# Two inputs of a routed-experts and attention kernel laid out by partition in memory, and the later expert weights moved to the sync queue

## The chip, the cores and the metric

The kernel runs on one core of one Trainium2 chip. The metric is the device time of one execution in microseconds. The kernel before took 671.89 us (median of three runs, 670.65 to 672.1). The engines are named as in the profile: PE is TensorE (PEld its weight loads), DVE is VectorE, ACT is ScalarE, POOL is GpSimd, SP is SyncE, which here only issues transfers. SPq and ACTq are the sequencers of SP and ACT when they issue a transfer. MB is 2^20 bytes in the text below.

## The reference: what is computed

```python
x = L0_attn_x                                   # 4 x 1024 x 128, fp32: 4096 tokens
x = x + 0.5 * ffn(layernorm(x), expert_sel, keys, values)
x = x + attention(layernorm(x), Wq, bq, Wk, bk, Wv, bv)     # causal, one head of 128, per sequence
x = x + 0.5 * ffn(layernorm(x), expert_sel, keys, values)

# ffn: 64 experts of size 128, each token goes to the 4 with the largest logits
sel = sigmoid(xf @ expert_sel.T);  sel_val, sel_idx = top_k(sel, 4)
h = einsum('nd,kde->nke', xf, keys)             # keys 64 x 128 x 128
out = einsum('nke,kev->nv', relu(h) * gates, values)        # values 64 x 128 x 128
```

`keys` and `values` are 4 MB each, `x` and the result 2 MB each. Everything is fp32.

## The kernel before, in words

The 4096 tokens are 32 tiles of 128, in two halves of 16 tiles (`HT = 16`). Four routes run one after another: routes 0 and 1 are the first expert layer on half 0 and half 1, routes 2 and 3 the last one; attention of each half lies between. A route normalises its tiles, makes logits, picks four experts for each token, and writes the normalised rows sorted by expert into a buffer in memory (`sorted_in_0`, `sorted_in_1`). An expert stage (`experts(r)`) then reads it back in groups of four tiles of 128 rows (tile `xin`, 256 KB a group), turns each tile on PE (L790), multiplies with the expert's keys (L803) and values (L814), and stores to `sorted_out`. The results are gathered by token by POOL (L574) and added by DVE (L1697).

Each engine runs its own hand-written program; the order of the work on an engine is the order in which the code is written, and semaphores tie them. What matters for this change is the first 110 us.

- **SP** (`def _(sp)`) issues, in this order: four loads of `x` (half 0, L406, 256 KB each), two of the nine fills of `sorted_in_0` with zeros (L422, 1 MB each), six small loads of attention weights (L410 to L413, into `w_in`, a part of tile `work`), the other seven fills, four loads of `x` (half 1), `load_experts(sp, 0)` and `load_experts(sp, 1)` (L379 keys, L380 values; a quarter of the experts each, 1 MB and 1 MB), and the eight fills of `sorted_in_1`. Then it waits in `scatter_done(0)` for all block scatters of half 0 (semaphores `x_sent`) and issues the first `xin` loads (L448). All these transfers stand in one queue (q1 in the profile).
- **POOL** issues the 32 block scatters of half 0 (`scatter_blocks`, L543, two for each of 16 tiles, from a ring of five tiles `x_block`), and then the 64 scatters of half 1 (`scatter(1)`, L557). They are in another queue (q0).
- **ACT** copies the rows of each block out of PSUM into the ring (`rows_out`, L1159). For tile `t` from 5 on it first waits until both scatters of tile `t - 5` have landed (`x_sent`). After the last tile it issues `load_experts(act, 2)` and `load_experts(act, 3)` in its own queue (q10), then the gates' exponentials, then `weights_out` (L1023, L1025).
- **PE** in `route_blocks` multiplies selection matrices and rows (L741, L749, L758), then route 1, then `turn_weights` (L613, three transposes of the attention weights), then `experts(0)`, whose first instruction waits for `xin_loaded[0]`, `vals_loaded[0]` and the ranks. At the start it also turns `expert_sel` (`turn_sel`, L607), which ACT copies out (`sel_out`, L1019) before the first logits.
- **DVE** makes the selection matrices and positions, and in `experts(r)` copies each group's keys into `wk` (L1722); it waits for `keys_loaded[i]` at the groups 2, 6 and 10 of route 0, and PE for `vals_loaded[i]` at the groups 4, 8 and 12.

At the end SP stores eight pieces of the result (L488, `store_out`).

Of the kernel before, what the change touches and what calls it, by code (L numbers as in the profile page):

```python
# [20 lines left out]
def moe_attention_macaron_kernel(nc, x, Wq, bq, Wk, bk, Wv, bv, expert_sel, keys, values, out):  # L21
# [5 lines left out]
    B, S, D = x.shape  # L27
    E = keys.shape[0]
# [7 lines left out]
    BT = S // P  # L36
# [29 lines left out]
    PARTS = 4  # L66
    EP = E // PARTS
# [7 lines left out]
    x_t = x.rearrange("b (t p) d -> p (b t) d", p=P)  # L75
    out_t = out.rearrange("b (t p) d -> p (b t) d", p=P)

    ctx = ExitStack()
    with ctx:
# [62 lines left out]
        w_in = Pm[:, 0, 0:4 * D].rearrange("p (j d) -> p j d", j=4)  # L142
# [135 lines left out]
        sel_turned = sem("sel_turned")  # L278
        sel_ready = sem("sel_ready")
        w_turned = sem("w_turned")  # L280
        w_ready = sem("w_ready")
# [95 lines left out]
        def load_experts(eng, i):  # L377
            es = slice(i * EP, (i + 1) * EP)
            eng.dma_start(keys_sb[:, es, :], keys[es].rearrange("k d e -> d k e")).then_inc(keys_loaded[i], 16)  # L379
            eng.dma_start(vals_sb[:, es, :], values[es].rearrange("k e v -> e k v")).then_inc(vals_loaded[i], 16)  # L380
# [23 lines left out]
        def _(sp):  # L404
# [3 lines left out]
            def load_weights():  # L408
                for j, w in enumerate((Wq, Wk, Wv)):
                    sp.dma_start(w_in[:, j, :], w).then_inc(w_loaded, 16)  # L410
# [8 lines left out]
            for h in range(HALVES):  # L419
# [6 lines left out]
                if h == 0:  # L426
# [3 lines left out]
                    load_experts(sp, 1)  # L430
# [172 lines left out]
        def _(pe):  # L603

            def turn_sel():
                pe.wait_ge(sel_loaded, 16)
                nc.tensor.transpose(bank67[:, 0, 0:E], w_in[0:E, 3, :], ident[0:E, 0:E]).then_inc(sel_turned, 1)  # L607

            def turn_weights():
                pe.wait_ge(w_loaded, 16 * 6)  # L610
                pe.wait_ge(owner_ready, 2)
                for j in range(3):
                    last = nc.tensor.transpose(bank67[:, 0, j * P:(j + 1) * P], w_in[:, j, :], ident[:, :])  # L613
                last.then_inc(w_turned, 1)

# [64 lines left out]
            def route_blocks():  # L680
                pe.wait_ge(const_ready, 18)
                route_turn(0, 0)
                turn_sel()
                pe.wait_ge(sel_ready, 1)
# [77 lines left out]
            def rank_first(k):  # L762
                if k == 2:
                    pe.wait_ge(w_ready, 1)
# [130 lines left out]
            def attend(pair):  # L895

                base = ATT_BASE[pair]

# [97 lines left out]
            turn_weights()  # L996
# [15 lines left out]
        def _(act):  # L1012
            nc.scalar.preload_act_table_set("natural_log_exp_and_others")
            act.dma_start(w_in[0:E, 3, :], expert_sel).then_inc(sel_loaded, 16)
            act.wait_ge(eps_ready, 1)

            def sel_out():
                act.wait_ge(sel_turned, 1)
                nc.scalar.copy(wT[:, 3, 0:E], bank67[:, 0, 0:E]).then_inc(sel_ready, 1)  # L1019
# [914 lines left out]
```

## Time and profile before

| what | value |
|---|---|
| median of three runs | 671.89 us (670.65 to 672.1) |
| profiled execution: its own time / its span | 670.72 us / 669.0 us |
| PE busy | 565.0 us (84%) |
| DVE, ACT, POOL busy | 386.4 us (58%), 365.6 us (55%), 425.6 us (64%) |
| mean granted clock of PE | 0.933 |
| chain that ended last, by engine | PE 54%, POOL 12%, DVE 11%, DMA 8%, issue 8%, ACT 5% |
| moved by DMA | 138.67 MB as the profile counts, mean 207 GB/s |
| q1 (SP), q0 (POOL), q10 (ACT), share of 16 DMA engines' span | 43.8%, 18.4%, 2.4% |
| packets: under 512 B, under 2 KB, under 8 KB, all | 12160, 56256, 93632, 95866 |

The span runs from the first to the last instruction, and 1.72 us of the execution's own time lie outside it. The share of an engine says little by itself here, since the stages have different limits. The chain of waits is the view that says which work could not have been later without moving the end. In 40 slices of 16.7 us the DMA engines are busy for nine tenths in each of the first six slices but the first, and for two tenths or less in the middle, where attention runs.

### The profile page before, as it was taken

How to read it: one execution, taken by the hardware profiler on the slowest of the kernel's cores; microseconds unless marked ns; L12 is line 12 of the kernel's file. 1: busy time of each engine (PE TensorE's matmuls, PEld its weight loads, DVE VectorE, ACT ScalarE, POOL GpSimd, SP SyncE). 2: the span in 40 equal slices, each digit the busy share in tenths (PEclk: the TensorE clock that was granted, in tenths of full speed). 3: DMA queues.
4: the chain of work that ended last, by engine and by line, in shares of the span. 5: the costliest groups of instructions: out<-in, count | busy, mean ns of one | idle time of the engine just before them, and what ended most of it. 6: DMA issues, size and time to landing. Idle time of an engine off the chain costs nothing.

```text
span 669.0 us, 15676 instructions
## 1 busy us (share of the span) xinstructions
PE 565.0 (84%) x4261; PEld 505.2 (76%) x4262; DVE 386.4 (58%) x1843; ACT 365.6 (55%) x750; POOL 425.6 (64%) x462
## 2 busy tenths in 40 slices
PE   2699818999989999488885599878999999999696
PEld 2699608998989998256663367666998989999596
DVE  7777642337723554555668835677467362655762
ACT  5286314776767666455562545554765556766400
POOL 3065667777027777777763777773777736777762
PEclk9999857999999999699995889987999999999989
DMA  8999997888768886222211111115887667998794
GB/s 310 388 334 408 329 320 231 280 275 265 230 227 277 280 267 210 83 52 55 53 44 32 44 51 54 55 52 177 276 269 222 195 200 226 279 273 263 208 356 142
DMA packets 95866, 138.67 MB, mean 207 GB/s; under 512 B 12160, under 2 KB 56256, under 8 KB 93632
## 3 DMA queue, kind: packets, MB, share of 16 engines
q1 hardware_dynamic: 77424, 94.65, 43.8%
q0 software_dynamic: 15616, 38.04, 18.4%
q10 hardware_dynamic: 2768, 5.28, 2.4%
q8 instruction: 28, 0.46, 0.3%
q14 instruction: 30, 0.25, 0.1%
HBM read 65.31 MB, written 72.61 MB: 206 GB/s over the span
## 4 chain that ended last, share of the span: by engine, by line
PE 54%; POOL 12%; DVE 11%; DMA 8%; issue 8%; ACT 5%; ACTq 0%; SPq 0%; DVEq 0%; POOLq 0%
PE bank L803 13%; PE bank L814 12%; POOL yg L574 11%; PE bank L790 6%; PE bank L891 4%; DMA sorted_out<-yout 4%; PE bank L966 3%; PE bank L943 3%; DVE res L1697 3%; PE bank L758 2%; PE bank L636 2%; PE bank L956 2%; DMA xin<-sorted_in 2%; DVE stats L1311 1%; DMA sorted_in<-yg,work 1%
## 5 line engine op out<-in xcount | busy, mean ns | idle before, releaser
L574 POOL DMA_INDIRECT yg<-sorted_out,pos x192 | 184.6, 961 | 99.0 <-issue 99.0
L557 POOL DMA_INDIRECT sorted_in<-xln,pos x192 | 187.6, 977 | 80.0 <-issue 57.2
L1722 DVE COPY wk<-keys_sb 128x128 f32 x528 | 89.8, 250 | 119.6 <-PE bank L803 103.8
L803 PE MATMUL bank<-sxT,wk 128*128 128x128 f32 x1056 | 143.3, 280 | 7.2 <-ACT sxT L1168 6.1
L814 PE MATMUL bank<-vals_sb,hT 128*128 x1056 | 140.1, 276 | 0.0
L803 PEld LDWEIGHTS bank<-sxT,wk 128*128 128x128 f32 x1056 | 130.8, 195 | 10.0 <-ACT sxT L1168 7.7
L814 PEld LDWEIGHTS bank<-vals_sb,hT 128*128 128x128 f32 x1056 | 128.8, 192 | 0.7 <-issue 0.2
L1182 ACT COPY yout<-bank 128x512 f32<-128x512 f32 x132 | 77.4, 586 | 51.0 <-PE bank L814 32.6
L1174 ACT ACTIVATE hT<-bank 128x512 f32<-128x512 f32 x132 | 79.1, 599 | 39.3 <-PE bank L803 39.1
L790 PE MATMUL bank<-ident,xin 128*128 128x128 f32 x528 | 82.3, 280 | 19.3 <-DMA xin<-sorted_in 18.2
L1168 ACT COPY sxT<-bank 128x512 f32<-128x512 f32 x132 | 77.8, 590 | 33.2 <-PE bank L790 33.0
L790 PEld LDWEIGHTS bank<-ident,xin 128*128 128x128 f32 x528 | 63.3, 145 | 23.6 <-issue 16.9
L1697 DVE SCALAR_TENSOR_TENSOR res<-yg,gate,res (+1 forms) x192 | 53.2, 348 | 46.7 <-DMA yg<-sorted_out,pos 46.7
L543 POOL DMA_INDIRECT sorted_in<-yg,work x32 | 32.6, 1018 | 45.2 <-ACT yg L1159 38.0
L624 PE MATMUL bank<-ident,xln 128*128 128x128 f32 x96 | 19.5, 341 | 32.6 <-ACT xln L1036 22.4
L624 PEld LDWEIGHTS bank<-ident,xln 128*128 128x128 f32 x96 | 13.7, 176 | 35.4 <-ACT xln L1036 25.4
L943 PE MATMUL bank<-work 128*128 128x512 f32 (+3 forms) x96 | 36.5, 491 | 3.4 <-DVE xin L1790 1.8
L966 PE MATMUL bank<-xin,work 128*128 128x128 f32 x288 | 37.2, 276 | 0.0
L1252 ACT COPY work<-bank 128x128 f32<-128x128 f32 (+7 forms) x32 | 20.3, 636 | 29.5 <-PE bank L956 29.5
L966 PEld LDWEIGHTS bank<-xin,work 128*128 128x128 f32 x288 | 34.5, 192 | 0.0
L1036 ACT ACTIVATE xln<-res,shift,rstd 128x128 f32<-128x128 f32 x76 | 31.4, 486 | 5.4 <-DVE shift L1315 5.4
L1828 DVE TENSOR_REDUCE nmax<-bank 128x1 f32<-128x128 f32 (+7 forms) x32 | 24.1, 754 | 11.6 <-PE bank L946 11.5
(228 smaller groups left out, 758.5 us busy)
## 6 DMA issues: line engine op xcount, KB each, us to landing
xin<-sorted_in SPq DMA_DIRECT2D x132, 256.0 KB
sorted_out<-yout SPq DMA_DIRECT2D x128, 256.0 KB
sorted_in<-work SPq DMA_DIRECT2D x17, 1024.0 KB, 13.2
sorted_in<-xln,pos POOLq DMA_INDIRECT x192, 2.2
yg<-sorted_out,pos POOLq DMA_INDIRECT x192
res<-in_L_attn_x_dram SPq DMA_DIRECT2D x8, 256.0 KB, 6.3
out_dram<-res SPq DMA_DIRECT2D x8, 256.0 KB, 3.8
sorted_out<-yout ACTq DMA_DIRECT2D x4, 256.0 KB
```

The source lines that it names most:

```text
L557: nc.gpsimd.indirect_dma_start(out=Xs[h], out_offset=bass.IndirectOffsetOnAxis(ap=pos[:, t, k:k + 1], axis=0), in_=xln[:, t, :], in_offset ...
L574: nc.gpsimd.indirect_dma_start(out=yg[:, m % YR, k, :], out_offset=None, in_=Ys[h], in_offset=bass.IndirectOffsetOnAxis(ap=pos[:, h * HT + ...
L790: last = nc.tensor.transpose(bank01[:, s, q * P:(q + 1) * P], xin[:, u, q, :], ident[:, :])
L803: last = nc.tensor.matmul(bank23[:, s, q * P:(q + 1) * P], wk[:, u, q, :], sxT[:, s, q * P:(q + 1) * P], start=True, stop=True)
L814: last = nc.tensor.matmul(bank45[:, s, q * D:(q + 1) * D], hT[:, s, q * P:(q + 1) * P], vals_sb[:, bass.ds(e, 1), :].rearrange("p o d -> p ...
L943: last = nc.tensor.matmul(score_bank[j % 2][:, c, 0:n], QT[:, row, i * P:(i + 1) * P], KT[:, row, c * 512:c * 512 + n], start=True, stop=n ...
L966: last = nc.tensor.matmul(bank23[:, j % 2, 0:D], PT[:, j % 2, n * P:(n + 1) * P], V[:, row, n, :], start=(n == 0), stop=(n == i))
L1168: nc.scalar.copy(sxT[:, u % 2, :], bank01[:, u % 2, :]).then_inc(sxT_ready, 1)
L1174: nc.scalar.activation(hT[:, (u + 1) % 2, :], bank23[:, (u + 1) % 2, :], ACT.Relu).then_inc(h_ready, 1)
L1182: nc.scalar.copy(yout[:, u % 2, :, :].rearrange("p q d -> p (q d)"), bank45[:, u % 2, :]).then_inc(y_ready, 1)
L1697: ins = nc.vector.scalar_tensor_tensor(tile_of(res, at), row, gate[:, bass.ds(at, 1), k:k + 1].rearrange("p o d -> p (o d)"), tile_of(res, ...
L1722: last = nc.vector.tensor_copy(wk[:, s, q, :], keys_sb[:, bass.ds(e, 1), :].rearrange("p o d -> p (o d)"))
```

## The change

Three things change.

First, the arrays are given to the kernel in another order in memory. `x` and the result are now `[128, 4, 8, 128]` (partition, sequence, tile, feature) instead of `[4, 1024, 128]`, so that the four tiles of one load or store are one run of 2 KB for each partition instead of four runs of 512 B. `keys` and `values` are `[128, 64, 128]` (partition, expert, element) instead of `[64, 128, 128]`, so that the 16 experts of a part are one run of 8 KB for each partition instead of 16 runs of 512 B. `expert_sel`, `Wq`, `Wk` and `Wv` are given transposed. The host lays them out before the launch and turns the result back after it.

Second, since those four are already transposed in memory, they are loaded straight into `wT`. `turn_sel`, `turn_weights`, `sel_out` and the copy in `weights_out` are gone with their semaphores; PE waits for `sel_loaded` before the first logits and for `w_loaded` at the start of the first attention.

Third, `load_experts` for part 0 stays where it was on SP, and the parts 1, 2 and 3 are issued by SP after the fills of `sorted_in_1`; ACT issues none.

```diff
-    x_t = x.rearrange("b (t p) d -> p (b t) d", p=P)
-    out_t = out.rearrange("b (t p) d -> p (b t) d", p=P)
+    x_t = x.rearrange("p b t d -> p (b t) d")
+    out_t = out.rearrange("p b t d -> p (b t) d")
...
+    AHEAD = 1
...
         def load_experts(eng, i):
             es = slice(i * EP, (i + 1) * EP)
-            eng.dma_start(keys_sb[:, es, :], keys[es].rearrange("k d e -> d k e")).then_inc(keys_loaded[i], 16)
-            eng.dma_start(vals_sb[:, es, :], values[es].rearrange("k e v -> e k v")).then_inc(vals_loaded[i], 16)
+            eng.dma_start(keys_sb[:, es, :], keys[:, es, :]).then_inc(keys_loaded[i], 16)
+            eng.dma_start(vals_sb[:, es, :], values[:, es, :]).then_inc(vals_loaded[i], 16)
...
-                    sp.dma_start(w_in[:, j, :], w).then_inc(w_loaded, 16)
+                    sp.dma_start(wT[:, j, :], w).then_inc(w_loaded, 16)
...
                     for c in range(RC, NT // CH):
                         load_x(c)
                     load_experts(sp, 0)
-                    load_experts(sp, 1)
+                else:
+                    for i in range(AHEAD, PARTS):
+                        load_experts(sp, i)
...
             def route_blocks():
                 pe.wait_ge(const_ready, 18)
                 route_turn(0, 0)
-                turn_sel()
-                pe.wait_ge(sel_ready, 1)
+                pe.wait_ge(sel_loaded, 16)
                 route_logits(0, 0)
...
                 if k == 2:
-                    pe.wait_ge(w_ready, 1)
+                    pe.wait_ge(owner_ready, HALVES)
...
+                if pair == 0:
+                    pe.wait_ge(w_loaded, 16 * 6)
...
             route(1)
-            turn_weights()
             experts(0)
...
-            act.dma_start(w_in[0:E, 3, :], expert_sel).then_inc(sel_loaded, 16)
+            act.dma_start(wT[:, 3, 0:E], expert_sel).then_inc(sel_loaded, 16)
...
-                        sel_out()
                         copy_turned(0, 0, turned_place(0, 0))
...
-                for i in range(2, PARTS):
-                    load_experts(act, i)
                 gate_exps(0)
...
+def _laid_out(name, a):
+    if name == 'L0_attn_x':
+        return a.reshape(a.shape[0], -1, 128, a.shape[2]).transpose(2, 0, 1, 3)
+    if name in ('L0_ffn_keys', 'L0_ffn_values'):
+        return a.transpose(1, 0, 2)
+    return a.T
```

The biases also pass through the last line of `_laid_out`, which leaves an array of one dimension as it is.

What stands on SP between the last loads of `x` and the first `xin` load, before (line numbers of the kernel before; `x4` is four times):

```order
L406 DMA res<-in_L_attn_x_dram 128x4x128 x4
L379 DMA keys_sb<-in_L_ffn_keys_dram 128x16x128
L380 DMA vals_sb<-in_L_ffn_values_dram 128x16x128
L379 DMA keys_sb<-in_L_ffn_keys_dram 128x16x128
L380 DMA vals_sb<-in_L_ffn_values_dram 128x16x128
L422 DMA sorted_in<-work 128x2048 x8
L448 DMA xin<-sorted_in 128x4x128 [waits x_sent3,x_sent2,x_sent4,x_sent1,x_sent0]
```

and the same place of the changed kernel, whose line numbers are its own:

```order
L402 DMA res<-in_L_attn_x_dram 128x512 x4
L375 DMA keys_sb<-in_L_ffn_keys_dram 128x2048
L376 DMA vals_sb<-in_L_ffn_values_dram 128x2048
L418 DMA sorted_in<-work 128x2048 x8
L375 DMA keys_sb<-in_L_ffn_keys_dram 128x2048
L376 DMA vals_sb<-in_L_ffn_values_dram 128x2048
L375 DMA keys_sb<-in_L_ffn_keys_dram 128x2048
L376 DMA vals_sb<-in_L_ffn_values_dram 128x2048
L375 DMA keys_sb<-in_L_ffn_keys_dram 128x2048
L376 DMA vals_sb<-in_L_ffn_values_dram 128x2048
L446 DMA xin<-sorted_in 128x4x128 [waits x_sent3,x_sent2,x_sent4,x_sent1,x_sent0]
```

The fills of `sorted_in_1` (x8) now stand behind one part of the experts instead of two, and three parts stand between them and the first `xin` load in the same queue.

On ACT the end of the block stage, before:

```order
L1159 COPY yg<-bank 112x384 [waits x_sent0,x_mm]
L1159 COPY yg<-bank 112x384 [waits x_mm]
L379 DMA keys_sb<-in_L_ffn_keys_dram 128x16x128
L380 DMA vals_sb<-in_L_ffn_values_dram 128x16x128
L379 DMA keys_sb<-in_L_ffn_keys_dram 128x16x128
L380 DMA vals_sb<-in_L_ffn_values_dram 128x16x128
L1096 ACTIVATE ge<-top 128x64
L1096 ACTIVATE ge<-top 128x64 [waits top_ready]
L1023 ACTIVATE bq_s<-bq_c 128x1 [waits w_loaded]
L1025 COPY wT<-bank 128x384 [waits w_turned]
```

and now:

```order
L1137 COPY yg<-bank 112x384 [waits x_sent0,x_mm]
L1137 COPY yg<-bank 112x384 [waits x_mm]
L1077 ACTIVATE ge<-top 128x64
L1077 ACTIVATE ge<-top 128x64 [waits top_ready]
L1006 ACTIVATE bq_s<-bq_c 128x1 [waits w_loaded]
L1146 COPY sxT<-bank 128x512 [waits slots_turned] x2
```

The four issues and the copy out of PSUM are gone, and the rest has closed up.

## Rows read from the trace of the kernel before

**Rows 1.** The chain of waits, 60 to 125 us: start us, us, what.

```profile
83.37 7.38 DMA sorted_in<-yg,work
...
90.76 0.39 SPq L448
...
91.20 12.10 DMA xin<-sorted_in
...
103.34 1.11 PE bank L790 x4
```

**Rows 2.** Busy time by window: bounds, us, five engines, PEclk, DMA share, GB/s.

```profile
20.00:24.00 4.00, 3.56 (x24) 3.47 (x23) 2.99 (x20) 0.49 (x1) 0.00 (x0) 1.00 1.02 428
...
32.00:38.00 6.00, 6.00 (x46) 5.83 (x45) 4.64 (x21) 3.09 (x9) 2.08 (x2) 1.00 1.11 301
...
84.00:103.00 19.00, 2.48 (x9) 1.22 (x7) 7.70 (x42) 2.27 (x7) 11.90 (x13) 0.50 1.04 320
```

**Rows 3.** The timeline, all engines, 60 to 110 us.

```profile
79.89 6.40 ACTq L380 DMA_DIRECT2D vals_sb<-in_L_ffn_values_dram  x1
...
84.49 0.90 PE L613 MATMUL bank<-ident,work 128*128 128x128 f32 x3
...
94.23 0.46 ACT L1025 COPY wT<-bank 128x384 f32<-128x384 f32 x1
```

**Rows 4.** The chain of waits, 0 to 60 us, at the first logits.

```profile
11.34 0.31 PE bank L607
...
11.68 0.21 ACT wT L1019
11.89 0.49 ACT nT L1044
```

**Rows 5.** Line L406, issues 28 to 29 us: min/median/max ns, first and last start.

```profile
L406 SPq DMA_DIRECT2D res<-in_L_attn_x_dram x2: 1612/4629/7646, 20.4 to 28.1; - x2
...
DMA to landing us min/median/max: 7.4/10.8/14.2
```

**Rows 6.** Line L380, the issue at 39.5 us (values of part 1).

```profile
L380 SPq DMA_DIRECT2D vals_sb<-in_L_ffn_values_dram x1: 4082/4082/4082, 39.5 to 39.5; - x1
...
DMA to landing us min/median/max: 13.4/13.4/13.4
```

**Rows 7.** Line L422, the last two fills of half 1.

```profile
L422 SPq DMA_DIRECT2D sorted_in<-work x2: 812/908/1005, 51.9 to 52.7; - x2
...
DMA to landing us min/median/max: 26.6/28.7/30.8
```

**Rows 8.** Line L543, landings of those issued 41 to 48 us.

```profile
DMA to landing us min/median/max: 5.8/6.0/6.7
```

**Rows 9.** Line L543, landings of those issued 62 to 69 us.

```profile
DMA to landing us min/median/max: 10.2/12.7/12.8
```

**Rows 10.** Line L543, landings of those issued 76 to 82 us.

```profile
DMA to landing us min/median/max: 7.8/9.6/10.3
```

**Rows 11.** Line L543, all block scatters, with landings in us.

```profile
L543 POOL DMA_INDIRECT sorted_in<-yg,work x32: 939/945/3012, 35.6 to 83.4; - x32
...
DMA to landing us min/median/max: 5.8/8.4/13.6
```

**Rows 12.** Line L406, landings of the loads issued from 0.8 to 1.8 us.

```profile
DMA to landing us min/median/max: 2.9/3.3/5.0
```

**Rows 13.** The timeline, POOL from 160 us and SP from 130 us.

```profile
167.93 1.22 POOL L557 DMA_INDIRECT sorted_in<-xln,pos  x1 [0.30 <-issue]
...
187.44 7.08 SPq L448 DMA_DIRECT2D xin<-sorted_in  x7
```

**Rows 14.** The chain of waits, 140 to 200 us, at the first gather.

```profile
188.79 4.89 DMA sorted_out<-yout
...
195.36 1.04 POOL yg L574
```

**Rows 15.** Line L488, landings of the last four stores of the result.

```profile
DMA to landing us min/median/max: 2.3/2.3/6.0
```

More of the change, by code:

```diff
@@ L26, in moe_attention_macaron_kernel @@
     P = 128
-    B, S, D = x.shape
-    E = keys.shape[0]
+    B, BT, D = x.shape[1:]
+    S = BT * P
+    E = keys.shape[1]
     TOP = 4
@@ L35, in moe_attention_macaron_kernel @@
     RC = HT // CH
-    BT = S // P
     BC = BT // CH
@@ L141, in moe_attention_macaron_kernel @@
         V = xin[:, :, :, :].rearrange("p u q d -> p (u q) d").rearrange("p (a b) d -> p a b d", a=2)
-        w_in = Pm[:, 0, 0:4 * D].rearrange("p (j d) -> p j d", j=4)
         nmax = sb("nmax", [P, 2, 1])
@@ L277, in moe_attention_macaron_kernel @@
         sel_loaded = sem("sel_loaded")
[L278 to L281, printed above, removed]
         stats_ready = sem("stats_ready")
@@ L603, in _ @@
         def _(pe):
[L605 to L614, printed above, removed]
             def turn_chunk(idx, to, tile0):
@@ L1013, in _, with scale_bias @@
             nc.scalar.preload_act_table_set("natural_log_exp_and_others")
-            act.dma_start(w_in[0:E, 3, :], expert_sel).then_inc(sel_loaded, 16)
+            act.dma_start(wT[:, 3, 0:E], expert_sel).then_inc(sel_loaded, 16)
             act.wait_ge(eps_ready, 1)
-            def sel_out():
-                act.wait_ge(sel_turned, 1)
-                nc.scalar.copy(wT[:, 3, 0:E], bank67[:, 0, 0:E]).then_inc(sel_ready, 1)
-            def weights_out():
+            def scale_bias():
                 act.wait_ge(w_loaded, 16 * 6)
                 nc.scalar.mul(bq_s[:, :], bq_c[:, :], SCALE)
-                act.wait_ge(w_turned, 1)
-                nc.scalar.copy(wT[:, 0:3, :], bank67[:, 0, 0:3 * P].rearrange("p (j n) -> p j n", j=3)).then_inc(w_ready, 1)
             def inverse_spread(idx, c):
@@ L1274, in _ @@
             route_blocks()
-            weights_out()
+            scale_bias()
             experts(0)
@@ L1914 @@
         'L0_ffn_expert_sel', 'L0_ffn_keys', 'L0_ffn_values']
+_OUT_LAST = (1, 2, 0, 3)
+def _laid_out(name, a):
[4 more added lines that the diff above has]
+    return a.T
 def kernel(**inputs):
@@ L1925 @@
     for name in _INS:
-        a = _np.ascontiguousarray(inputs[name])
+        a = _np.ascontiguousarray(_laid_out(name, _np.asarray(inputs[name])))
         arrays[f"in_{name}_dram"] = a
         args.append(nc.dram_tensor(f"in_{name}_dram", a.shape, _mybir.dt.from_np(a.dtype), kind="ExternalInput").ap())
-    shape = inputs['L0_attn_x'].shape
+    shape = arrays["in_L0_attn_x_dram"].shape
     out = nc.dram_tensor("out_0_dram", shape, _mybir.dt.float32, kind="ExternalOutput").ap()
@@ L1932 @@
     r = _run(nc, [arrays], core_ids=[0])
-    return r.results[0]["out_0_dram"]
+    y = r.results[0]["out_0_dram"].transpose(_OUT_LAST)
+    return _np.ascontiguousarray(y).reshape(inputs['L0_attn_x'].shape)
```

## The prediction, on record before the run

> **What bounds the kernel now.** I read the page's chain shares first: PE, POOL and DVE carry most of the span in stages the change does not touch. So I followed the chain of waits in order of time to the places it does touch, and found two. The large one is the hand-over from the block stage to the first expert stage [rows 1]. POOL issues the last block scatter at 83.37 us; it lands 7.38 us later; at 90.76 SP may issue the first `xin` loads, and the second of them lets PE go on only at 103.34, 12.1 us after the first was issued. From there PE is on the chain nearly without a gap until its last product of route 0. In those 20 us the chain holds only transfers, and the window 84 to 103 has the DMA engines at a share of 1.04 [rows 2]: they are saturated, by the weights of parts 2 and 3 that ACT has issued [rows 3]. The small place is at the first logits, where turning and copying `expert_sel` stand on the chain [rows 4].
>
> The question is therefore when the queues before the first `xin` load are empty. Landings of single lines give that. The last loads of `x` land at 28.1 + 7.4 = 35.5 us [rows 5]. Parts 0 and 1 of the experts, 4 MB behind them in the same queue, are in at 39.5 + 13.4 = 52.9 [rows 6]: 17.4 us, or 4.35 us per MB. The eight fills of half 1, 8 MB, are in at 52.7 + 30.8 = 83.5 at the latest [rows 7]: 30.6 us, 3.8 us per MB beside the block scatters. The last of them was issued at 52.7, so SP itself is not what is late.
>
> **The change part by part.** *First logits.* PE's transpose (0.31 us) and ACT's copy (0.21) leave the chain [rows 4]: -0.5 us. What is late next is the copy of nT (0.49), which then follows the four transposes directly. Everything up to the last block scatter moves forward by this 0.5.
>
> *Attention weights.* The three transposes on PE (0.90 us at 84.49) and ACT's copy (0.46 at 94.23) go too [rows 3], but PE waits there for `xin` anyway [rows 1]. Nothing, and the loads themselves keep their place. The new wait for `w_loaded` at the first attention is for loads of the first 20 us: nothing.
>
> *Issues leave ACT.* ACT spent 6.40 us in one of the four alone [rows 3]. Behind them stand the gates' exponentials, needed late in route 0, and the first copy of `sxT`, which waits for PE. Hidden before, and gone now: nothing, on top of what the queue gives.
>
> *The queue.* Now the sum of when the SP queue is empty. Fills (8 KB runs) go at 428 GB/s when alone, and a window of expert part 0 and 1 (512 B runs) at 301 GB/s at an equally full share [rows 2]. So 1 MB costs 2.45 us in long runs and 3.5 in short ones. How long runs read from memory into SBUF in this queue the trace does not show; the bounds are these two. I take the fills' figure, for it is the row with the same run length, and the direction is the only difference. The 1 MB of `x` behind the first fills gains 0.9 (3.5 - 2.45 rounded down): its end goes from 35.5 to 34.6. Part 0, 2 MB, partly beside scatters: 2.9 per MB, between 2.45 alone and 3.8 beside scatters, 5.8 us, to 40.4. The fills take their 30.6 us, to 71.0 instead of 83.5. Then 6 MB of parts 1 to 3: until 84 beside scatters at 3.8, which is 3.4 MB; the last 2.6 MB at 2.9, 7.5 us, so the queue is empty at 91.5. With 3.8 throughout it is 94. If the long runs read no faster than the short ones, part 0 takes 8.7 and the fills end at 73.9; the 6 MB then take 4.35 per MB until 84 and 3.5 after it, to 97, or 4.35 throughout, to 100.
>
> *The last block scatter.* Issued at 83.4 - 0.5 = 82.9. How long it takes to land depends on what stands beside it: 5.8 to 6.7 us beside the experts' short runs [rows 8], 10.2 to 12.8 in the middle of the fills [rows 9], 7.8 to 10.3 at their end, where POOL already issues less often [rows 10]. It now stands beside runs of 8 KB, so I take the 9.6 of the last group: landed at 92.5 (bounds 5.8 and 13.6 [rows 11]: 88.7 and 96.5). It and the queue come in together, at 92.5. The Trainium skill ("DMA: Bandwidth & Descriptors", Queues, rings and completion order) says that an engine takes turns between queues a whole packet at a time, so a queue with long packets takes the larger part from its neighbour. By that rule this landing gets longer, and the trace agrees, 6.0 against 12.7 us.
>
> *The first `xin` loads.* Issued at 92.5 into an empty queue. The first loads of `x`, of the same size and also into an empty queue, land after 2.9 us for the first and 3.3 for the second, with 0.4 to 0.5 between issues [rows 12]: the second `xin` is in at 92.5 + 0.4 + 3.3 = 96.2 instead of 103.3. That is 7.1 us, which holds the 0.5 from above. PE starts at the clock of 1.2 GHz in both (granted 0.50 between 84 and 103 [rows 2]), so its ramp costs the same.
>
> *The ring.* ACT may fill a place of the ring only when the scatters of five tiles earlier have landed. The 32 scatters come over 47.8 us, one each 1.54 us [rows 11], so ten of them cover 15.4 us, against a longest landing of 13.6. The fills now reach back over the first tiles, where the experts' short runs were. Cost between 0 and 2; I take 0.3.
>
> *Does the rest keep it?* POOL's scatters of half 1 end at 169.2 whatever PE does, and the first `xin` load of route 1 is issued at 187.44 [rows 13]. That is 18 us of slack, so a gain of 7 passes through. The chain then goes over the last store of route 0 to the first gather at 195.36 [rows 14], which starts with it. *The result's stores* have runs of 2 KB: the last one lands after 2.3 us [rows 15], and a quarter of the runs may save 0 to 0.6; 0.2.
>
> Sum: -7.1 + 0.3 - 0.2 = -7.0 us against the profiled execution's own time of 670.72, so 663.7. The median of the runs shown is 1.2 above that execution; I put the same 7.0 to it: 664.9, and round down to 664.5, as the landing of the last scatter has more room below (6.4 us behind its issue before) than above.
>
> **The rivals.** *A. Long runs bring nothing.* If rows of 512 B already run at full rate, the queue empties at 97, the second `xin` is in at 97 + 3.7 = 100.7, and 2.6 us are gained: 669.3 (at 100, nothing: 672). Against it: 428 and 301 GB/s at the same share [rows 2]. For it: the fast rows write to memory, and the slow ones read. The Trainium skill (same page, Specifications) puts full rate at 512 B and more; by that rule this rival holds, and the trace of before disagrees for what it shows.
>
> *B. Both come in early.* The scatter lands after 6.4 us and all long runs go at 2.45 us per MB once POOL thins out: empty at about 89.5, the second `xin` at 93.2, 10.1 us gained, and 0.5 less of a stall: 661. For it: POOL issues few scatters after 77 us.
>
> *C. Slower: the ring runs full.* The place is ACT's wait on `x_sent`. From about 55 us on the scatters stand beside nothing but 8 KB runs, to the very end, while before they had short ones beside them from 80 us [rows 3]. If landings grow past 15.4 us, each of the last 1.8 rounds of the ring (18 scatters) is that much longer. At 18 us: 1.8 x 2.6 = 4.7 us of stall, the last one lands 10.6 later than before, 0.5 comes off, and the second `xin` is in at 109.3: 6 us slower, 677.9. The point at which it decides is a landing of about 15.9 us. For it: 12.7 us already [rows 9]. Against: landings fell again to 9.6 with POOL's own pace [rows 10], while the same fills still ran.
>
> *D. The gain is made and eaten* by a later stage that was waiting on POOL or its transfers: 18 us of slack speak against it [rows 13]. It gives 670 to 671.9.
>
> **How the numbers follow.** A difference of under 0.2% (1.3 us) could not be told from no change here. Forecast 0.60, with its own range of 661.5 to 668.5; A 0.13; B 0.15; C 0.08; D 0.04. Of A 0.10 is faster by over 0.2%, 0.01 within it and 0.02 slower; D lies within it. Faster: 0.60 + 0.15 + 0.10 = 0.85; same 0.01 + 0.04 = 0.05; slower 0.08 + 0.02 = 0.10. The range goes down to 658, which is B with a scatter that lands at the lower bound, and up to 671, past A's time; C and A's end are left out.
>
> **What would show it.** In the profile after: the copy of nT right behind the four transposes. The last fill of half 1 in near 71 us; near 74 or later means A. Parts 1 to 3 in between 90 and 95, and a GB/s of around 400 in 70 to 90. The landing of the late block scatters between 8 and 12 us, ACT waiting for `x_sent` for no more than 1 us in all; over 15 us means C. The second `xin` group on PE at 96 us, and from there every stage 7 us earlier, with the first gather at 188 instead of 195. The forecast is wrong if PE's first key product starts after 100 us, or if it starts at 97 and the end has not moved with it.

## The result, and the profile after

Over 20 runs of each, side by side on the same chip, the changed kernel takes 667.51 us (median; 661.36 to 672.11) and the kernel before 670.88 us (665.40 to 674.61). The ratio is 0.9948, with a 95% interval of 0.9927 to 0.9968: some 3.4 us faster, where 7.0 were forecast. The forecast of 664.5 us is 3.0 us too low; the measured time lies in its range. The difference is clear of the noise, and well under 2%.

The first profiled execution of the changed kernel was the slowest of its 20 runs (672.11 us, in a slower state than the others), so the rows here come from a second one of the same kernel (own time 662.58 us, span 660.9), and the first is named where it differs. The page of the changed kernel, busy time and DMA:

```profile
span 660.9 us, 15657 instructions
...
PE 565.1 (86%) x4257; PEld 504.8 (76%) x4258; DVE 387.8 (59%) x1843; ACT 362.7 (55%) x744; POOL 424.2 (64%) x462
...
DMA packets 86714, 138.67 MB, mean 210 GB/s; under 512 B 12288, under 2 KB 48128, under 8 KB 83456
...
q10 hardware_dynamic: 720, 1.08, 0.4%
```

The bytes are the same 138.67 MB, in 86714 packets instead of 95866, and ACT's queue q10 has lost the weights (2.4% before). The engines' busy times are as before to within 3 us.

The chain of waits, from the last tiles of half 0 to the first expert products (start us, us, what), which answers to [rows 1]:

```profile
66.40 17.46 DMA sorted_in<-yg,work
...
83.88 0.02 ACTq L1136
...
85.22 2.23 POOL sorted_in L541
...
87.75 9.87 DMA sorted_in<-yg,work
...
97.64 2.74 DMA xin<-sorted_in
...
100.51 2.10 PE bank L776 x8
102.61 1.42 PE bank L789 x8
```

Before, the last scatter was issued at 83.37 us and landed at 90.75, and then the second `xin` took 12.10 us beside the weights. Now that load takes 2.74 us (4.27 in the first execution; 3.7 were forecast), but it starts at 97.64 instead of 91.20. Most of what the loads give is taken back ahead of them: a scatter issued at 66.40 us needs 17.46 us to land, ACT waits for it (L1136, the wait of the ring), POOL issues the last scatter at 87.75, and that one lands 9.87 us later. PE starts at 100.51 instead of 103.34 (102.66 in the first execution).

What ACT's row copies waited for, 40 to 95 us, and the landings of all 32 block scatters of the same kernel, against [rows 11]:

```profile
L1137 ACT COPY yg<-bank x27: 460/479/484, 40.2 to 84.3; 112x384 f32<-112x384 f32 x27
...
DMA sorted_in<-yg,work: 11.8, 5
...
L541 POOL DMA_INDIRECT sorted_in<-yg,work x32: 938/943/2226, 35.3 to 87.7; - x32
...
DMA to landing us min/median/max: 6.7/12.2/18.8
```

The median landing went from 8.4 to 12.2 us and the longest from 13.6 to 18.8; ACT stood 11.8 us in five waits of the ring. The windows, in the columns of [rows 2]:

```profile
32.00:38.00 6.00, 6.00 (x40) 5.90 (x40) 4.46 (x19) 2.94 (x9) 2.10 (x2) 1.00 1.04 420
60.00:80.00 20.00, 17.35 (x126) 15.95 (x124) 12.40 (x59) 7.58 (x20) 9.61 (x11) 0.91 1.00 349
80.00:90.00 10.00, 5.01 (x24) 2.47 (x24) 4.79 (x12) 2.11 (x7) 5.05 (x4) 0.82 0.96 397
90.00:100.00 10.00, 0.00 (x0) 0.00 (x0) 6.74 (x41) 0.00 (x0) 5.86 (x6) 0.50 0.43 159
```

The 301 GB/s at 32 to 38 us have become 420. The same window holds two kinds of loads in both kernels: until about 35 us the last loads of `x` (in at 35.5 us before and at 21.4 + 13.6 = 35.0 now), then part 0 of the experts. From 60 to 80 us, where the fills end, the engines move less than before, 349 GB/s against 366. And look at the last row: from 90 to 100 us PE does nothing, and the DMA engines are busy for 0.43 of the time. The queue of SP holds nothing behind the weights but the `xin` loads, and these wait for the last scatter.

How the experiments are read. The spans of single executions do not separate kernels that differ by 0.5%: from the first gather of POOL to the end one execution takes 469.2 us (this one) and another 475.2 (the first, same kernel), in stages that no edit here touches. So each experiment is read by its median and, for the mechanism, by the start of that first gather, which was at 195.36 us before [rows 14]. It is at 191.74 here and at 195.23 in the first execution, so this mark too moves by 3.5 us between two executions of one kernel, and a difference of that size in it shows nothing by itself.

### The profile page after: what moved, and what is told of

It reads as the page before. It is cut to its first block, busy times and chain, and to the rows that moved or that the text cites. A ratio compares the mean times of both kernels' runs of the same rounds, so it can differ in the third digit from the quotient of the medians.

```text
span 670.4 us, 15657 instructions
## 1 busy us (share of the span) xinstructions
PE 570.3 (85%) x4257; PEld 510.9 (76%) x4258; DVE 386.1 (58%) x1843; ACT 364.1 (54%) x744; POOL 423.7 (63%) x462
## 2 busy tenths in 40 slices
DMA packets 86714, 138.67 MB, mean 207 GB/s; under 512 B 12288, under 2 KB 48128, under 8 KB 83456
## 4 chain that ended last, share of the span: by engine, by line
PE 56%; POOL 13%; DVE 10%; issue 9%; DMA 8%; ACT 4%; SPq 0%; DVEq 0%; ACTq 0%; POOLq 0%
PE bank L789 14%; PE bank L800 13%; POOL yg L572 12%; PE bank L776 7%; PE bank L877 4%; DMA sorted_in<-yg,work 4%; PE bank L931 3%; PE bank L954 3%; DVE res L1675 2%; PE bank L623 2%; PE bank L944 2%; PE bank L744 2%; DMA xin<-sorted_in 1%; DVE stats L1289 1%; PE bank L611 1%
## 5 line engine op out<-in xcount | busy, mean ns | idle before, releaser
L789 PEld LDWEIGHTS bank<-sxT,wk 128*128 128x128 f32 x1056 | 132.6, 197 | 7.4 <-issue 5.5
L611 PEld LDWEIGHTS bank<-ident,xln 128*128 128x128 f32 x96 | 13.6, 175 | 32.7 <-ACT xln L1017 17.2
L1806 DVE TENSOR_REDUCE nmax<-bank 128x1 f32<-128x128 f32 (+7 forms) x32 | 24.1, 753 | 12.6 <-PE bank L934 12.6
```

The source lines that it names most:

```text
L789: last = nc.tensor.matmul(bank23[:, s, q * P:(q + 1) * P], wk[:, u, q, :], sxT[:, s, q * P:(q + 1) * P], start=True, stop=True)
```

## The experiments

Each was timed in five rounds beside the kernel before, in three groups; intervals are 95%. The median of the kernel before was 669.87 us beside the first four kernels (up to the ring of seven), 668.85 beside the three with weights behind the `xin` loads and the one with runs of 2 KB, and 669.97 beside the last four (without the parts, the repetition of the layout, and the two between the orders). All measured differences but that of the kernel without the parts are under 1%.

**The same kernel again**, as a yardstick for the others.

> The changed kernel itself, once more, as the control for the kernels beside it. Theory R (the ring): the queue before the first xin load empties some 10 us earlier than before, as forecast, but the block scatters stand beside 8 KB runs from the first tile on, land after 10 to 17 us instead of 6 to 13, and ACT waits for its ring of five tiles for 5 to 11 us. It expects 0.995 of before again, and in the profile ACT waits on x_sent of over 4 us in all. Theory T (a matter of the run): the profiled execution was an unlucky one; the ring does not stall as a rule, and the missing half of the 7 us was lost elsewhere. It expects ACT waits of under 2 us in this profile.

Measured: 667.22 us, ratio 0.9967 (0.9940 to 0.9993). Its profile is the one above. ACT waits 11.8 us for the ring, as theory R has it (over 4); theory T (under 2) fails.

**The layout alone**: the first two parts of the change (the arrays, and what they make superfluous at the first logits and in the attention weights) with the order of before.

```diff
                     load_experts(sp, 0)
-                else:
-                    for i in range(AHEAD, PARTS):
-                        load_experts(sp, i)
+                    load_experts(sp, 1)
...
+                for i in range(2, PARTS):
+                    load_experts(act, i)
                 gate_exps(0)
```

> The changed kernel with the issue order of before: parts 0 and 1 on SP ahead of the fills of half 1, parts 2 and 3 on ACT after the block stage. Layout, direct wT loads and the removed transposes stay. Theory R: the ring stalls less than in the changed kernel, since the fills start 5 us later, but the last 4 MB still stand before the first xin load; they now cost 2.45 to 3.8 us per MB instead of 4.35, 4 us less. It expects 0.993 to 0.997 of before, block scatters that land after 8 to 12 us. Theory T: the order is worth the larger part, so this kernel is at 0.998 to 1.0.

> The layout alone with the order of before, again, as the measure for the two beside it. Both theories expect 0.988 to 0.994 of before.

Measured, twice: 664.45 us, ratio 0.9908 (0.9877 to 0.9938), and 664.34 us, ratio 0.9913 (0.9889 to 0.9937). Both medians lie under all those of the changed kernel, and it beats the kernel before clearly. Against the changed kernel beside it the intervals just miss each other (0.9938 and 0.9940); against the 20 runs above they overlap. Theory R forecast less of a gain (0.993 to 0.997), theory T almost none. Its chain:

```profile
83.89 7.93 DMA sorted_in<-yg,work
...
91.84 4.73 DMA xin<-sorted_in
...
96.71 2.00 PE bank L774 x8
```

Its landings over all block scatters, and what its engines moved:

```profile
L539 POOL DMA_INDIRECT sorted_in<-yg,work x32: 937/944/1831, 35.3 to 83.9; - x32
...
DMA to landing us min/median/max: 3.1/8.7/12.2
...
80.00:90.00 10.00, 4.74 (x23) 2.09 (x22) 7.47 (x29) 1.46 (x6) 4.66 (x4) 0.72 0.85 312
90.00:100.00 10.00, 3.29 (x15) 2.96 (x16) 5.47 (x32) 1.17 (x2) 7.16 (x8) 0.50 1.01 358
```

Here no scatter takes over 12.2 us, ACT never waits for the ring, and the last one is issued at 83.89 and in at 91.82. (In the repetition the longest takes 14.6 us and ACT waits once, for 3.4 us; the last one is issued at 83.72 and in at 90.70.) The loads of `xin` then share the engines with parts 2 and 3 from ACT's queue, and the second takes 4.73 us (6.86 in the repetition) instead of 12.10: the weights, issued at 81.2 to 82.6 us in four issues of 0.34 to 0.71 us, are in by 95.6 instead of 103.5. From 90 to 100 us the engines are at a share of 1.01, not 0.43. The first gather is at 189.09 and 190.71.

**The order alone**: the arrays of before, loads in the new order.

```diff
                     load_experts(sp, 0)
-                    load_experts(sp, 1)
+                else:
+                    for i in range(1, PARTS):
+                        load_experts(sp, i)
...
-                for i in range(2, PARTS):
-                    load_experts(act, i)
```

> The kernel before with only the new order: part 0 on SP ahead of the fills of half 1, parts 1 to 3 on SP behind them, none on ACT; layout and transposes as before. Theory R: the fills (8 KB runs) stand beside the first tiles as in the changed kernel, but from the end of the fills on the scatters stand beside short runs and land after 6 to 8 us again; the queue empties at 97 to 100 us, so the first xin load is late for that reason. It expects 0.998 to 1.003 of before. Theory T: the order alone gives 0.996 or less.

Measured: 673.03 us, ratio 1.0047 (1.0017 to 1.0077), slower. SP in its timeline:

```profile
45.85 32.22 SPq L380 DMA_DIRECT2D vals_sb<-in_L_ffn_values_dram  x1
78.52 5.66 SPq L379 DMA_DIRECT2D keys_sb<-in_L_ffn_keys_dram  x1
...
92.31 3.00 SPq L380 DMA_DIRECT2D vals_sb<-in_L_ffn_values_dram  x1
95.51 13.53 SPq L450 DMA_DIRECT2D xin<-sorted_in  x7
```

With runs of 512 B a single issue behind the fills holds SP for 32.22 us, and SP is done with the weights only at 95.3, after the last scatter is in. The `xin` loads follow at 95.51 behind weights that are still moving (8.12 us on the chain), and PE starts at 103.76. The first gather is at 196.94. The ratio is just above the 0.998 to 1.003 of theory R, and far from theory T. So the layout brings 5.4 to 6.2 us (by the medians and by the ratios of its two measurements), the order alone costs some 3, and with the layout it still takes back some 2 to 4.

**A ring of seven**: two more places for the rows of a block, in `xin`, which is free then.

```diff
-    X_RING = 5
+    X_RING = 7
...
+        def x_slot(i, a):
+            return x_block_yg[0:XH, i, a, :] if i < in_yg else x_block_xin[0:XH, i - in_yg, a, :]
```

> The changed kernel with a ring of seven tiles instead of five, the two more in the tile xin, which is free until the first xin load. Theory R: seven tiles cover 21 us, more than any landing seen, so ACT's waits on x_sent go to nothing and the block stage ends 3 to 6 us earlier; the last scatter still waits its own 8 to 14 us, so 1 to 5 us come off: 0.988 to 0.994 of before. Theory T: the ring does not matter, the time stays within 0.1% of the changed kernel.

Measured: 668.56 us, ratio 0.9971 (0.9942 to 1.0). That is the time of the changed kernel (0.9967), where theory R forecast 0.988 to 0.994. The waits are gone, and nothing is gained:

```profile
L1143 ACT COPY yg<-bank x20: 459/479/481, 39.9 to 81.0; 112x384 f32<-112x384 f32 x20
...
PE bank L750: 11.2, 10
...
83.66 12.64 DMA sorted_in<-yg,work
...
96.36 3.01 DMA xin<-sorted_in
...
99.50 1.94 PE bank L782 x8
```

The last scatter is issued 4.1 us earlier (83.66 against 87.75) and lands only 1.3 us earlier (96.30 against 97.62). The last weights are in at 52.3 + 43.5 = 95.8 us, those of the changed kernel at 53.4 + 43.8 = 97.2. Scatters and weights end within 0.5 us of each other with either ring. So ACT's waits are a symptom: what the ring no longer holds back waits in the DMA engines instead.

**Weights behind the `xin` loads**, three ways: parts 2 and 3 behind the first four loads; part 3 alone; and parts 0 and 1 ahead of the fills with 2 and 3 behind. The edit of the first:

```diff
-                    for i in range(AHEAD, PARTS):
+                    for i in range(AHEAD, 2):
                         load_experts(sp, i)
...
                     for g in range(UN):
                         load(g, n0 + g, g % UN)
+                    if r == 0:
+                        for i in range(2, PARTS):
+                            load_experts(sp, i)
```

> The changed kernel with only part 1 of the experts behind the fills of half 1; SP issues parts 2 and 3 after the first four xin loads. Runs so far: the layout alone gives 0.991, the order alone 1.005, both 0.996; a ring of seven took ACT's waits away and the last block scatter then landed 12.6 us after its issue, at the same time as before it. Theory Q (what ends last is the landing of the last block scatter, and it is late by what SP's queue moves beside it, wherever the ring waits): with 4 MB less ahead of it the queue is empty near 78 us, the last scatter is issued at 83 and lands after 3 to 5 us, the second xin load is in at 90 to 92 us instead of 96 to 103, 10 us or more before the kernel before. It expects 0.983 to 0.988 of before. Theory W (the weights themselves must be in before route 0 can run): part 2 is wanted at group 6, part 3 at group 10, and they now compete with xin and stores; PE or DVE wait there for 5 us or more and the time is 0.991 or above.

> As the kernel beside it, but parts 1 and 2 behind the fills and only part 3 after the first four xin loads. Theory Q: 2 MB less ahead of the last scatter than in the changed kernel: the queue is empty near 85 us, the scatter lands after 6 to 9 us, the second xin is in at 93 to 96 us: 0.988 to 0.992 of before, between the kernel beside it and the changed one. Theory W: as good as the kernel beside it or better, since part 2 is in early.

> The new layout with parts 0 and 1 ahead of the fills of half 1, as in the kernel before, and parts 2 and 3 issued by SP after the first four xin loads (before: by ACT after the block stage). Theory Q: the same 4 MB leave the place ahead of the last scatter as in the first kernel of this call, the fills only end later, at 78 us: equal to it within 0.2%, 0.983 to 0.988 of before. Against the layout alone (0.991) it tells what parts 2 and 3 in front of xin cost. Theory W: waits at groups 6 and 10 of 5 us or more in both, 0.991 or above.

Measured: 670.34 us, 1.0045 (1.0015 to 1.0075); 665.63 us, 0.9943 (0.9919 to 0.9968); 666.31 us, 0.9961 (0.9935 to 0.9988). The chain of the last one:

```profile
83.81 3.68 DMA sorted_in<-yg,work
...
87.50 2.74 DMA xin<-sorted_in
...
90.37 1.42 PE bank L777 x6
91.79 17.28 DMA xin<-sorted_in
...
109.11 1.11 PE bank L777 x4
```

PE starts 13 us earlier than before, and then stands 17.28 us for the fifth `xin` load, which is queued behind the 4 MB of weights. The first gather is at 195.36 in this execution, where it was before. With part 3 alone the second wait is 10.66 us, and in the first of the three it is 15.27. Bytes that are moved behind the first loads are met again at the fifth. So theory Q fails here (0.983 to 0.988 forecast for the first and the third, 0.988 to 0.992 for part 3 alone). Theory W has the numbers (0.991 or above, waits of 5 us or more), though what PE waits for is an `xin` load beside the weights and not the weights themselves.

**Transfers in runs of 2 KB**: the fills of half 1 and the loads of parts 1 to 3 in quarters, on the changed kernel. The loads (the fills are cut the same way, and the counts of the waits follow):

```diff
+                            for c in range(4):
+                                ec = slice(i * EP + c * EP // 4, i * EP + (c + 1) * EP // 4)
+                                sp.dma_start(sb_t[:, ec, :], dr[:, ec, :]).then_inc(sm[i], 16)
```

> The changed kernel with every transfer of 1 MB of the fills of half 1 and of the parts 1 to 3 cut into four of 256 KB whose runs are 2 KB for each partition instead of 8 KB. Same bytes, same order, same queue. Theory P (turns between queues go by packet, so long packets beside the scatters make them late): packets of 2 KB give the scatters a larger share; they land after 6 to 9 us, as beside the short runs of the kernel before, ACT's waits on x_sent go to under 2 us, and the second xin is in at 95 to 97: 0.988 to 0.993 of before. Theory V (only the volume counts): the landings stay at 10 to 17 us and the time at 0.995 to 0.998; if runs of 2 KB are slower to move, above that.

Measured: 670.5 us, ratio 1.0021 (0.9994 to 1.0048). Its landings over all block scatters, and SP:

```profile
L550 POOL DMA_INDIRECT sorted_in<-yg,work x32: 937/942/1842, 35.3 to 80.8; - x32
...
DMA to landing us min/median/max: 4.3/7.2/9.4
...
27.71 51.16 SPq L424 DMA_DIRECT2D sorted_in<-work  x31
...
92.21 2.07 SPq L437 DMA_DIRECT2D vals_sb<-in_L_ffn_values_dram  x4
94.47 6.27 SPq L455 DMA_DIRECT2D xin<-sorted_in  x3
...
94.47 10.50 DMA xin<-sorted_in
```

The median landing falls from 12.2 to 7.2 us and no scatter takes over 9.4, as theory P has it. But the edit does two things at once: the packets are shorter, and SP is held in the issues of the fills until 78.9 us, so that no weights are queued behind them before. Which of the two brings how much this kernel does not show; the next one separates them. And the time does not fall: the engines move 298 GB/s from 60 to 80 us instead of 349, SP is held in its issues until 94.3, and the second `xin` then takes 10.50 us. What the scatters win, the queue of SP loses.

**Without the loads of parts 1 to 3**, to price their 6 MB. This kernel leaves out more than the lines shown: a smaller bound on the owner of a tile makes every expert stage take one of the 16 experts of part 0, and the waits of PE and DVE for parts 1 to 3 go. The engines do the same work, but the result is not that of the layer; the kernel serves to measure only.

```diff
                 else:
-                    for i in range(AHEAD, PARTS):
-                        load_experts(sp, i)
+                    pass
```

> The changed kernel without the loads of parts 1 to 3 (6 MB); every tile of the expert stages takes one of the 16 experts of part 0, by a smaller bound on the owner, so that the work on the engines is the same. Theory S (the sum of the transfers up to the middle of route 0 is the bound; the order only decides where its wait shows, and how long the DMA engines stand half idle meanwhile): 6 MB gone are 15 us of transfers; the last block scatter lands after about 3 us, the second xin is in near 90 us and, unlike with parts 2 and 3 behind xin, nothing comes after it: PE's first key product at 92 to 93 us instead of 103 to 104, 0.981 to 0.986 of before. Theory F (the front is bound by something else, the scatters' own path or the first xin loads): PE starts no earlier than 98 us, or starts early and the end does not follow: 0.990 or above.

Measured: 657.39 us, ratio 0.9806 (0.9779 to 0.9833), 12.6 us less. The end of its chain before the first key product:

```profile
91.91 0.24 DVE slot_i L1332
...
94.21 0.18 DVE wk L1697
...
94.53 2.04 PE bank L788 x8
```

No transfer is on it: the `xin` loads are issued at 87.5 us, and DVE's ranks and the first `wk` decide. So with 6 MB less to move the first key product is at 94.53 us, against 98.71 with the layout alone and 102.61 with the change, and what remains there is DVE's. The forecast was 92 to 93 us and a ratio of 0.981 to 0.986. Its first gather is at 185.18.

This kernel also shows part of what made the block scatters late. Up to 66 us it gives the engines the same transfers in the same order as the changed kernel, with the same packets of 8 KB in the fills; only the 6 MB that the changed kernel queues behind the fills are absent. The landings of the five block scatters issued from 58 to 66 us:

```profile
DMA to landing us min/median/max: 7.9/9.4/13.0
```

and the same of the changed kernel:

```profile
DMA to landing us min/median/max: 13.9/15.4/18.8
```

The scatters take 9.4 us instead of 15.4, and the last fill is in at 32.2 + 38.8 = 71.0 here, against 32.0 + 43.0 = 75.0 in the changed kernel. The kernels with weights behind the `xin` loads stand between: with 2 MB behind the fills the scatters of that window take 14.3 us (median) and the last fill is in at 72.6, with 4 MB 15.1 us and 73.1. These are single executions; three with 6 MB behind the fills give 15.4, 15.6 and 14.6 us. So weights queued behind the fills already delay the fills and the scatters, long before their turn. The length of the packets beside the scatters is the same in all four, and so it can't be the whole cause. It has a part: with nothing queued behind the fills either, runs of 2 KB gave 6.1 us in this window, though at 312 GB/s instead of 364. That some of the 16 engines are done with their share of the fills early and go on to the weights would explain it, but no view shows the engines apart.

**Between the two orders**, on the layout: part 2 behind the fills and 3 on ACT (with 0 and 1 ahead), and parts 1 and 2 behind the fills, 3 on ACT (with 0 ahead).

```diff
                     load_experts(sp, 0)
                     load_experts(sp, 1)
+                else:
+                    for i in (2,):
+                        load_experts(sp, i)
...
-                for i in range(2, PARTS):
-                    load_experts(act, i)
+                load_experts(act, 3)
```

> New layout, parts 0 and 1 ahead of the fills of half 1 as before, part 2 on SP behind the fills, part 3 alone on ACT after the block stage. Theory S: in the layout-only kernel the DMA engines had a share of 0.94 between 60 and 80 us and 0.85 between 80 and 90, so about 3 us of transfers found no work; part 2 fills that hole and is out of the way of the first xin loads. The last scatter lands after 5 to 8 us, PE's first key product is at 95 to 98 us: 0.985 to 0.991 of before, equal to the layout alone or up to 0.4% better. Theory Q (what SP's queue holds ahead of the last scatter decides): 2 MB more ahead of it, so it lands later than in the layout-only kernel and the time is 0.991 to 0.995.

> As the kernel beside it, but part 1 too stands behind the fills of half 1: part 0 ahead of them, parts 1 and 2 behind, part 3 on ACT. Theory S: the same bytes ahead of the last scatter, so the same end, but the fills stand beside the first block scatters from 40 us on as in the changed kernel, the ring of five is waited for by 5 us or more, and the last scatter is issued at 86 to 88 us instead of 84: 0.2 to 0.5% slower than the kernel beside it. Theory Q: no difference between the two.

Measured: 666.8 us, 0.9966 (0.9940 to 0.9991), and 666.52 us, 0.9937 (0.9918 to 0.9957). By the medians, moving part 2 alone behind the fills gives 2.5 us of the loss of 2.8. The first lies beyond what either theory forecast for it (0.985 to 0.991, and 0.991 to 0.995). In it the last scatter is late again, without a stall of over 1.3 us at the ring:

```profile
84.53 10.87 DMA sorted_in<-yg,work
...
95.42 3.24 DMA xin<-sorted_in
...
90.00:100.00 10.00, 1.21 (x6) 1.19 (x7) 5.42 (x34) 0.09 (x1) 6.80 (x7) 0.50 0.54 188
```

In the second the ring stalls much more, 15.1 us in seven waits, and the last scatter is issued at 86.86, as theory S has it; but it is in at 97.42, and the kernel is not slower than the first, as S wanted by 0.2 to 0.5%. Their intervals overlap, and the second's overlaps that of the layout alone too. Both stand at a first gather of 191.6 us. Once more a long stall of the ring does not set the time.

## Why the prediction came out half right

By the sign that the prediction set itself it is wrong: PE's first key product was not to start after 100 us, and it starts at 102.61 (104.46 before). Two more of its signs point away from it: the last fill is in at 75.0 us, where 71 was forecast and 74 or later was to mean rival A, and ACT waits for the ring for 11.8 us where at most 1 was allowed. The sign on the rate held (390 GB/s from 70 to 90 us, around 400 forecast). That the time lies in the range is owed to the width of the range, which takes in A's 669.3, and not to the sum.

The place was right: the hand-over at 83 to 103 us is where the gain arises, PE starts 2.8 us earlier there (0.7 in the first execution), and the first gather 3.6 us earlier (0.1). Nothing later takes it back: the first `xin` load of route 1 is issued at 183.71 us, 3.7 earlier than in [rows 13], and POOL's scatters of half 1 end at 174.4, so 9 us of the 18 of slack are used. The size was half, and these steps of the sum failed.

*The last block scatter (failed; the step that decides).* Forecast: issued at 82.9, in at 92.5, together with the queue. Measured: issued at 87.75, in at 97.62. In the sum this is two terms. The ring was to cost 0.3 (0 to 2); the last scatter is issued 4.9 us later than forecast, of which ACT's waits are about 4.1 (by the ring of seven, 83.66). The landing of 9.6 us was close for a last scatter that starts late (9.87), and wrong for one that starts on time (12.64). So mending the first term alone would have mended nothing.

*The queue (failed; too short).* Forecast empty at 91.5 to 94. The last fill came in at 32.0 + 43.0 = 75.0 us instead of 71.0, and the last weights at 97.2. The term at fault is the price of a MB: I took 3.8 us for the fills beside scatters, from the stretch after 53 us [rows 7], where nothing was queued behind them in SP's queue; the 8 MB from 40.0 (part 0 in, 40.4 forecast) to 75.0 took 4.4 each. Without the 6 MB behind them they are in at 71.0, the time forecast. So the price was right for fills with nothing behind them, and the step that failed is that the weights behind them would cost nothing before the fills were in. The 6 MB behind them took 22.2 us, 3.7 each, where I let the last 2.6 MB go at 2.9.

*The tail (missing from the sum).* I treated the DMA engines as one pipe that is full and then empty. The windows of the changed kernel at its end:

```profile
90.00:92.00 2.00, 0.00 (x0) 0.00 (x0) 1.90 (x12) 0.00 (x0) 0.00 (x0) 0.50 0.63 261
92.00:94.00 2.00, 0.00 (x0) 0.00 (x0) 1.93 (x13) 0.00 (x0) 1.26 (x2) 0.50 0.40 163
94.00:96.00 2.00, 0.00 (x0) 0.00 (x0) 1.09 (x7) 0.00 (x0) 1.66 (x2) 0.50 0.30 113
96.00:98.00 2.00, 0.00 (x0) 0.00 (x0) 1.57 (x12) 0.00 (x0) 1.43 (x2) 0.50 0.24 85
```

The share falls step by step from 0.63 to 0.24. From 90 to 97 us only 1.17 MB (as the profile counts) are moved, which at the 397 GB/s of the ten us before take 3 us. By this estimate the tail is about 4 us of the missing gain. I read it as engines that run dry one after another while a few still hold packets of both queues; which engines these are no view shows, so that stays a reading. It is not shown that the last scatter would have landed sooner with the tail gone. The order of before fills just this tail: with weights in a third queue the `xin` loads wait for nothing but the last scatter.

*The first `xin` loads (right).* 2.74 us for the second in an empty queue, and 2.73 to 3.24 in six other kernels, 0.4 + 3.3 forecast; PE at 100.51 instead of 96.2 only because of the start.

*Long runs (right in the mean).* From 32 to 38 us the rate is 401 to 427 GB/s in all twelve profiled executions with the new arrays, against 295 and 301 in the two with runs of 512 B, at a share of 1.02 and more in all. The prediction called the window of before one of parts 0 and 1; its first 3.5 us are loads of `x`, also in runs of 512 B, so that the rate stands. Rival A, whose end at 97 us and `xin` at 100.7 match the observed times, is right in its numbers by accident: its reason was that long runs are no faster, and the layout alone, with its 5.4 to 6.2 us, shows that they are. The Trainium skill ("DMA: Bandwidth & Descriptors", Specifications) puts full rate at 512 B and above; by that rule the layout alone would bring nothing, and the traces disagree. Rival B did not come in: the last scatter took 9.87 us and not 6.4, and what stood behind part 0 took 3.7 to 4.4 us per MB, not 2.45.

*Rival C (right in mechanism, wrong in sign).* Landings grew past its threshold of 15.9 us, to 18.8, and the ring ran full for 11.8 us. It was to make the kernel 6 us slower; but the time lost at the ring came off the landing of the last scatter, as with seven places. The Trainium skill ("DMA: Bandwidth & Descriptors", Queues, rings and completion order) says that an engine serves its queues a whole packet at a time. The trace with runs of 2 KB goes the way of that rule, 7.2 against 12.2 us, but the landings of 9.4 and 15.4 us beside the same packets of 8 KB show that something else counts as much. The two bounds I had for this landing (5.8 and 13.6) were both from the trace of before, with fewer long packets and nothing behind the fills.

*First logits (right, and lost).* The copy of nT follows the transposes directly, and the first block scatter starts at 35.3 instead of 35.6 us. But the last one, where the ring does not stall, starts at 83.66 to 83.89, not at 82.9, and so no earlier than the 83.37 of before. Where the gain of the start goes between them stays open.

*Attention weights, the issues that left ACT, the slack* held as forecast: none shows on the chain. *The stores*: the last four land after 2.0/2.0/5.7 us against 2.3/2.3/6.0 [rows 15], 0.3 less as taken; no kernel changed them alone.

## What to carry to other kernels

Take the two halves of such a change apart: here the layout was worth 5.4 to 6.2 us, and the order of the loads took some 2 to 4 of them back. A load queued behind others is not free until its turn comes: here 6 MB behind the fills made the fills 4 us later and the scatters beside them 6 us slower to land. Before moving a large load ahead, ask what is left for the DMA engines while the last small transfer lands; here work in another queue that filled that tail was worth more than an empty queue for the next load. A stall of a ring beside saturated DMA engines is first a symptom: price it by its last landing, not by the sum of its waits.

## What the hardware showed beyond that

A small indirect scatter (two issues a tile) took 2.8 to 18.9 us to land, depending on what was in the queue beside it: at most 9.4 us beside runs of 2 KB, up to 18.9 beside 8 KB, and beside the same fills of 8 KB 9.4 us (median) with nothing queued behind them and 15.4 with 6 MB. The issue of one 1 MB load can hold SP for 32.22 us when it stands behind fills and has runs of 512 B; with runs of 8 KB it took 2.9 to 7.0 in the changed kernel. And loads of `x` into an empty queue were no faster in runs of 2 KB (3.3/3.5/3.7 us for the first three) than in runs of 512 B [rows 12]: here run length mattered where the engines were full, and not for a short transfer alone.
